# Moving the fp4 product of x's grid with its scales from VectorE to GpSimd in an attention and FFN block

## The chip, the cores and the metric

The kernel runs on the 8 cores of one Trainium2 chip. Each core takes one of the 8 batches and runs the whole block on it; no core talks to another. The metric is device time in microseconds of the slowest core. Five engines of a core work from lists of their own, each in its fixed order: TensorE (PE in the profile, its weight loads PEld), VectorE (DVE), ScalarE (ACT), GpSimd (POOL) and SyncE (SP), which here only issues DMAs. They meet only at semaphores.

## The reference

For each batch x is 1024 × 256 (float32). Its layer norm feeds two branches, and x plus both is the result:

```python
xn = _layernorm(x, axis=-1)
x = x + _L0_attn_ref(xn, W_Q, W_K, W_V, W_G, W_O, gn_weight, gn_bias) + _L0_ffn_ref(xn, w_gate, w_up, w_down)
```

The first branch is a retention layer of 8 heads of 32: queries and keys with xPos rotation, scores with a decay by distance and no softmax, a group norm per head, a SiLU gate and an output product. The second is a gated FFN (256 to 704 to 256) whose linear layers quantise both operands to fp4 in blocks of 16:

```python
def fp4_quant_dequant(x):
    xb = x.reshape(shape[:-1] + (shape[-1] // BLOCK, BLOCK))
    scale = jnp.max(jnp.abs(xb), axis=-1, keepdims=True) / 6.0
    scale = jnp.maximum(scale, jnp.float32(1e-12))
    xn = xb / scale
    idx = jnp.searchsorted(_MID, jnp.abs(xn))
    q = _GRID[idx] * jnp.sign(xn) * scale
    return q.reshape(shape)
```

The last line's product, grid value times scale of the block, for the activations x of the FFN, is the operation that the change moves.

## The kernel before, in words

A core's 1024 rows are 8 tiles of 128 rows (tile t is 0 to 7, `LAST` is 7). Weights stay in SBUF. Float32 products are made from high and low parts in float32r (`..._hi`, `..._lo`), three matmuls for one. What an engine does to a tile is cut into small functions, each with the waits that it needs, and each engine has a list of calls written out by hand: `start`, `first_step`, `second_step`, `step(i)` for i = 3 to 6, and `finish`. The opening (`start` and the first two steps) also quantises and turns the weights of the FFN (`largest`, `divide`, `difference`, `to_grid`, `rescale`, `turn`, `turn_rest`, `high_part`, `low_part`) and centres those of the attention branch (`centre_qkvg`, `qkvg_...`); what it does in which order follows from the order in which SyncE's queue issues the loads. `step(i)` works at the same time on the projections of tile i, the attention output of tile i − 1, the FFN's second half of tile i − 2, and the quantisation of tile i + 1.

The quantisation of x, tile t:
- ScalarE `normalise` makes `xn` (two buffers); VectorE `x_largest` takes `x_max` per block, `x_reciprocal` and `x_inverse` make `x_inv`; GpSimd `x_size` makes the scales `x_scale` from `x_max`.
- GpSimd `x_divide` makes `x_quot` = `xn` times `x_inv`; ScalarE `x_magnitude` writes its magnitude, raised by a large factor so that it rounds to the grid's step, to `x_magic_of(t)` (PSUM bank 7, but bank 6 for tile 0 and SBUF for tile 1).
- VectorE `x_difference` and `x_to_grid` turn both into the signed grid value, which lies in `x_magic_of(t)` again, and `x_rescale` (line 841) multiplies it with the scales into `xq`.
- TensorE `turn_x` (line 1548) transposes `xq` into PSUM bank 6; ScalarE `xq_high_part` (line 1190) and VectorE `xq_low_part` (line 859) split it; the FFN's first products `gate_up` (lines 1503 to 1505) follow.

On TensorE a step begins with `project_qk(i)`, `turn_x(i)`, then the transpositions `turn_z`, `turn_h`. On VectorE it begins with `mask_first(i - 1)`, `rope_sines(i)` (line 848, waits for `project_qk(i)`), `xq_low_part(i)`, and a few entries later come `h_inverse(i - 1)` (line 881), the low parts of h (lines 939, 945, 951) and `rope_cosines(i)` (line 853). GpSimd's list of a step begins with `h_divide(i - 1)` (line 606), which waits for `h_inverse(i - 1)`, and goes on with `rope_sum` (593), `x_size` (576), `x_divide` (581), `variance` (613), `root` (618), `y_gains` (623), `x_low_part` (586), `shift` (629), `z_sum` (635) and `gate_gain` (600). ScalarE's `h_magnitude` (1243) needs `h_divide`; `square_y` (1258) stands behind it and makes `y_sq` for VectorE's `y_variance` (909).

PSUM bank 6 serves three things in turn: the transposed `xq`, the product of keys and values that `keep_state` adds to the state (its semaphore is `kv_add`), and the scales of h.

## Time and profile before

| | |
|---|---|
| median of 3 runs | 142.82 us (142.59 to 143.28) |
| the profiled execution's own time | 142.86 us |
| its span, from the first to the last instruction of the slowest core | 141.1 us (core 7) |
| spans of the eight cores | 137.9 to 141.1 us |
| mean granted clock of TensorE | 0.988 on cores 4, 6 and 7, 1.000 on the others |
| busy share of TensorE, VectorE, ScalarE, GpSimd | 92%, 85%, 56%, 68% |
| a step (i = 3 to 6) | 13.16 us |

A profile shows one execution on the slowest core. Busy times are those of instructions with data; a matmul's record reaches beyond the start of the next, as they are pipelined. Views used here: the page's shares, the cores' spans, stretches with the busy time of each engine, timelines of one engine in order of time, groups of like instructions, and the chain of work that ended last. In a timeline the bracket at a row's end gives the time for which the engine was idle before it and what released it.

### The profile page before, as it was taken

To read this page: it belongs to the slowest core of one execution; us is meant where nothing else is said; L and a number is where in the kernel's file an instruction comes from. 1 tells how busy PE (TensorE), PEld (TensorE's weight loads), DVE (VectorE), ACT (ScalarE), POOL (GpSimd) and SP (SyncE) were. 2 spreads that over 40 slices of the span, in tenths; PEclk is the share of its full clock that TensorE was granted. 3 is DMA by queue.
4 is the path that set the end of the run, shared out by engine and by line. 5 is a ranking of instruction groups with operands and counts; after the bars stand their busy time and mean duration, and the time that the engine had idled before them with its cause. 6 is when DMAs were issued, how large, how long until landed. Compare 5 with 4: busy or idle time off the path is not lost.

```text
span 141.1 us, 3039 instructions; the slowest of 8 cores (137.9 to 141.1 us)
## 1 busy us (share of the span) xinstructions
PE 129.9 (92%) x1148; PEld 109.9 (78%) x1148; DVE 120.0 (85%) x258; ACT 78.6 (56%) x200; POOL 95.4 (68%) x113
## 2 busy tenths in 40 slices
PE   0996779999999999999999999999999999998792
PEld 0993268797788887888888888898888888886691
DVE  0288989499989879999898999889988988999881
ACT  4204895977786887627473845665553705265140
POOL 1459789488999896993777497569738853477500
PEclk9999977999999999999999999999999999999999
DMA  3799999995000000001000100010001001000002
GB/s 98 159 258 336 290 341 341 318 261 200 30 0 2 5 0 5 0 0 37 5 0 0 42 0 0 0 44 0 0 9 35 0 0 40 2 0 30 12 0 74
DMA packets 6030, 10.48 MB, mean 74 GB/s; under 512 B 640, under 2 KB 4352, under 8 KB 5888
## 3 DMA queue, kind: packets, MB, share of 16 engines
q1 hardware_dynamic: 5872, 10.23, 23.7%
q8 instruction: 9, 0.15, 0.4%
q10 hardware_dynamic: 144, 0.07, 0.2%
q14 instruction: 5, 0.04, 0.1%
HBM read 9.24 MB, written 1.05 MB: 73 GB/s over the span
## 4 chain that ended last, share of the span: by engine, by line
PE 69%; DVE 12%; DMA 8%; SPq 5%; ACT 2%; issue 2%; DVEq 0%
PE banks L1503 11%; PE banks L1505 11%; PE banks L1504 10%; DMA by_head<-const_by_head_dram 8%; PE banks L1509 6%; PE banks L1510 4%; PE banks L1589 4%; PE banks L1606 2%; PE banks L1574 2%; PE banks L1755 2%; PE banks L1677 2%; PE banks L1722 2%; SPq L430 1%; PE banks L1648 1%; PE banks L1643 1%
## 5 line engine op out<-in xcount | busy, mean ns | idle before, releaser
L1503 PE MATMUL banks<-w_gu_hi,xqT_hi 128*128 128x512 f32 (+1 forms) x48 | 18.8, 392 | 0.3 <-ACT yT L1253 0.3
L1505 PE MATMUL banks<-w_gu_hi,xqT_lo 128*128 128x512 f32 (+1 forms) x48 | 18.0, 375 | 0.0
L1504 PE MATMUL banks<-w_gu_lo,xqT_hi 128*128 128x512 f32 (+1 forms) x48 | 17.9, 372 | 0.0
L606 POOL TENSOR_TENSOR h_quot<-h,h_inv 128x704 f32<-128x704 f32 x7 | 9.7, 1392 | 11.8 <-DVE h_inv L881 11.6
L593 POOL TENSOR_TENSOR qk<-qk_cos,qk_sin 128x512 f32<-128x512 f32 x8 | 11.1, 1392 | 4.5 <-DVE qk_cos L853 4.5
L1503 PE MATMUL banks<-w_qkvg_hi,xT_hi 128*128 128x512 f32 x32 | 13.5, 420 | 0.0
L618 POOL TENSOR_TENSOR rstd<-var_eps,power 128x9 f32<-128x9 f32 x7 | 12.8, 1827 | 0.5
L1505 PE MATMUL banks<-w_qkvg_hi,xT_lo 128*128 128x512 f32 x32 | 12.6, 394 | 0.0
L1504 PE MATMUL banks<-w_qkvg_lo,xT_hi 128*128 128x512 f32 x32 | 12.5, 391 | 0.0
L1509 PE MATMUL banks<-w_dn_both,hT_hi 128*128 128x256 f32 x42 | 11.5, 297 | 0.0
L1515 PE MATMUL banks<-ident 128*128 128x128 f32 x44 | 7.6, 356 | 3.8 <-DMA ident<-const_ident_dram 3.8
L551 POOL TENSOR_TENSOR raw<-raw,w_inv 128x1024 f32<-128x1024 f32 (+2 forms) x5 | 8.1, 1629 | 4.0 <-DVE w_inv L776 3.9
L1510 PE MATMUL banks<-w_dn_both,hT_hi 128*128 128x256 f32 x42 | 10.8, 281 | 0.0
L600 POOL TENSOR_TENSOR gate_gn<-gate,gn 128x512 f32<-128x512 f32 x8 | 10.4, 1294 | 0.1
L1503 PEld LDWEIGHTS banks<-w_gu_hi,xqT_hi 128*128 128x128 f32 x48 | 9.0, 188 | 1.7 <-issue 0.7
L1515 PEld LDWEIGHTS banks<-ident 128*128 128x128 f32 x44 | 7.3, 191 | 3.8 <-DMA ident<-const_ident_dram 3.8
L1505 PEld LDWEIGHTS banks<-w_gu_hi,xqT_lo 128*128 128x128 f32 x48 | 9.0, 188 | 1.3
L1504 PEld LDWEIGHTS banks<-w_gu_lo,xqT_hi 128*128 128x128 f32 x48 | 9.1, 189 | 1.0
L848 DVE SCALAR_TENSOR_TENSOR qk_sin<-banks,rstd,waves 128x512 f32<-128x512 f32 x8 | 6.0, 748 | 3.9 <-PE banks L1505 3.9
L565 POOL TENSOR_TENSOR raw<-raw,w_scale 128x1024 f32<-128x1024 f32 (+2 forms) x5 | 8.1, 1628 | 0.4
L1509 PEld LDWEIGHTS banks<-w_dn_both,hT_hi 128*128 128x128 f32 x42 | 7.9, 188 | 0.5
L1510 PEld LDWEIGHTS banks<-w_dn_both,hT_hi 128*128 128x128 f32 x42 | 7.9, 188 | 0.3
(172 smaller groups left out, 413.0 us busy)
## 6 DMA issues: line engine op xcount, KB each, us to landing
waves<-const_waves_dram SPq DMA_DIRECT2D x1, 2304.0 KB, 15.8
x_in<-in_x_dram SPq DMA_DIRECT2D x8, 128.0 KB, 10.4
raw<-in_w_gu_dram SPq DMA_DIRECT2D x2, 512.0 KB, 9.2
xT_in<-in_xT_dram SPq DMA_DIRECT2D x8, 128.0 KB, 9.7
out_dram<-y_out SPq DMA_DIRECT2D x8, 128.0 KB, 1.8
waves<-const_waves_dram SPq DMA_DIRECT2D x2, 384.0 KB, 11.9
raw<-in_w_down_dram SPq DMA_DIRECT2D x2, 352.0 KB, 10.9
w_qkg<-in_w_qkg_dram SPq DMA_DIRECT2D x1, 512.0 KB, 9.5
```

The lines of the kernel that those rows point to most:

```text
L551: pool.tensor_tensor(blocks(raw[:, cols]), blocks(raw[:, cols]), spread(w_inv[:, at]), ALU.mult).then_inc(w_divided, 1)
L565: pool.tensor_tensor(blocks(raw[:, cols]), blocks(raw[:, cols]), spread(w_scale[:, at]), ALU.mult).then_inc(w_rounded[n], 1)
L593: pool.tensor_tensor(qk[:], qk_cos[:], qk_sin[:], ALU.add).then_inc(rope_add, 1)
L600: pool.tensor_tensor(gate_gn[:, t % 2, :, :], gate[:].unsqueeze(1).broadcast_to([P, 2, D]), gn[:], ALU.mult).then_inc(gate_scaled, 1)
L606: pool.tensor_tensor(blocks(h_quot[:]), blocks(h[:]), spread(h_inv[:]), ALU.mult).then_inc(h_divided, 1)
L618: pool.tensor_tensor(rstd[:, (t + 3) % RING, 0:1 + H], var_eps[:], power[:], ALU.pow).then_inc(rstd_ready, 1)
L1503: pe.matmul(out, hi[:, k], w_hi[:, k], start=start, stop=False)
L1504: pe.matmul(out, hi[:, k], w_lo[:, k], start=False, stop=False)
L1505: return pe.matmul(out, lo[:, k], w_hi[:, k], start=False, stop=stop)
L1509: pe.matmul(b_sum, part, both[:, 0, :], start=start, stop=False)
L1510: return pe.matmul(b_sum, part, both[:, 1, :], start=False, stop=False)
L1515: pe.transpose(b_qk[:, 0:P], ident[:], ident[:])
```

## The change

The product `x_rescale` goes from VectorE's lists to GpSimd's: in a step as the last entry, in the opening at three places. So that GpSimd finds its operands, `x_to_grid` writes the grid value to a new SBUF tile `x_grid` instead of `x_magic_of(t)`; `x_scale` gets two buffers. Three waits are new: GpSimd's `x_rescale` waits for `x_to_grid` as VectorE's did, `x_largest` waits until `x_size` of the tile before has read `x_max`, and `turn_x` waits for `keep_state` of two tiles before (`kv_add`), which the order on VectorE had ensured until now. Besides, the lists of all engines and the order of the loads are rearranged. The diff, cut to what matters for the steps, the opening's GpSimd list, the loads and the waits:

```diff
-        x_scale = sb("x_scale", [P, D // BLOCK])
+        x_scale = sb("x_scale", [P, 2, D // BLOCK])
...
+        x_grid = sb("x_grid", [P, D])
...
                 load(0)
+                load(1)
                 load(2)
-                load(1)
                 load_gate_up(0)
                 load_gate_up(1)
                 load_qk()
+                load_v()
                 load_gate_up(2)
-                load_v()
+                load_tables(0)
+                load_gains()
+                load_turned(0)
+                load(4)
+                load_by_head()
+                load_g()
...
-                load_tables(1)
-                load_turned(0)
                 load(7)
-                load_g()
-                load_by_head()
-                load_gains()
-                load_tables(0)
...
             def x_size(t):
 
                 pool.wait_ge(x_peak, t + 1)
-                pool.tensor_scalar(x_scale[:], x_max[:], 1.0 / 6.0, 1e-12, ALU.mult, ALU.max).then_inc(x_scaled, 1)
+                pool.tensor_scalar(x_scale[:, t % 2, :], x_max[:], 1.0 / 6.0, 1e-12, ALU.mult, ALU.max).then_inc(x_scaled, 1)
+
+            def x_rescale(t):
+
+                pool.wait_ge(x_gridded, t + 1)
+                pool.wait_ge(x_scaled, t + 1)
+                pool.tensor_tensor(blocks(xq[:]), blocks(x_grid[:]), spread(x_scale[:, t % 2, :]), ALU.mult).then_inc(x_quant, 1)
...
                 divide(1)
                 rescale(0)
+                size(1)
+                size(2)
+                x_rescale(0)
                 divide(2)
-                size(1)
+                x_size(1)
+                x_divide(1)
                 rescale(1)
                 x_low_part(0)
-                size(2)
-                x_divide(1)
                 rescale(2)
                 divide(3)
-                x_size(1)
                 size(3)
                 rope_sum(0)
+                x_rescale(1)
                 divide(4)
                 x_low_part(1)
...
                 rope_sum(1)
-                x_size(2)
                 rescale(4)
                 variance(0)
                 x_divide(2)
                 root(0)
                 y_gains(0)
+                x_size(2)
                 x_low_part(3)
+                shift(3)
+                x_rescale(2)
                 z_sum(0)
...
                 h_divide(i - 1)
                 rope_sum(i)
-                x_size(i + 1)
                 x_divide(i + 1)
                 variance(i - 1)
+                x_size(i + 1)
                 root(i - 1)
-                y_gains(i - 1)
                 if exists(i + 2):
                     x_low_part(i + 2)
+                y_gains(i - 1)
+                gate_gain(i)
                 if exists(i + 2):
                     shift(i + 2)
                 z_sum(i - 1)
-                gate_gain(i)
+                x_rescale(i + 1)
...
             def x_largest(t):
 
                 dve.wait_ge(x_normed, t + 1)
+                if t >= 1:
+                    dve.wait_ge(x_scaled, t)
...
-                dve.scalar_tensor_tensor(x_magic_of(t), x_magic_of(t), LEAST, x_quot[:], ALU.max, ALU.subtract).then_inc(x_gridded, 1)
-
-            def x_rescale(t):
-
-                dve.wait_ge(x_gridded, t + 1)
-                dve.wait_ge(x_scaled, t + 1)
-                dve.tensor_tensor(blocks(xq[:]), blocks(x_magic_of(t)), spread(x_scale[:]), ALU.mult).then_inc(x_quant, 1)
+                dve.scalar_tensor_tensor(x_grid[:], x_magic_of(t), LEAST, x_quot[:], ALU.max, ALU.subtract).then_inc(x_gridded, 1)
...
                 x_largest(i + 1)
+                residual(i - 3)
                 x_reciprocal(i + 1)
-                residual(i - 3)
                 z_low_part(i - 2)
                 h_inverse(i - 1)
+                rope_cosines(i)
                 h_low_part0(i - 2, b_hT, hT_hi, hT_lo)
                 h_low_part2(i - 2, b_hT, hT_hi, hT_lo)
                 h_low_part1(i - 2, b_hT, hT_hi, hT_lo)
-                rope_cosines(i)
+                y_variance(i - 1)
+                h_size(i - 1)
+                x_inverse(i + 1)
                 h_difference(i - 1)
-                x_inverse(i + 1)
-                y_variance(i - 1)
                 h_to_grid(i - 1)
-                h_size(i - 1)
                 h_rescale(i - 1)
                 h_products(i)
                 h_largest(i)
                 x_difference(i + 1)
+                keep_state(i - 1)
                 y_product(i - 1)
+                h_reciprocal(i)
                 x_to_grid(i + 1)
-                keep_state(i - 1)
-                h_reciprocal(i)
                 mask_last(i)
-                x_rescale(i + 1)
...
                 h_difference_last()
+                h_low_part2(LAST - 1, b_hT_next, hT_hi, hT_lo)
                 h_to_grid_last()
                 y_variance(LAST)
-                h_low_part2(LAST - 1, b_hT_next, hT_hi, hT_lo)
                 h_low_part1(LAST - 1, b_hT_next, hT_hi, hT_lo)
...
                 xq_high_part(i)
+                if exists(i + 2):
+                    x_mean(i + 2)
                 h_high_part0(i - 2, b_hT, hT_hi)
-                h_high_part1(i - 2, b_hT, hT_hi)
                 z_high_part(i - 2)
                 copy_y(i - 1)
-                if exists(i + 2):
-                    x_mean(i + 2)
+                h_high_part1(i - 2, b_hT, hT_hi)
                 if exists(i + 2):
                     x_variance(i + 2)
+                if exists(i + 2):
+                    x_high_part(i + 2)
                 h_magnitude(i - 1)
                 square_y(i - 1)
+                silu_gates(i)
                 x_magnitude(i + 1)
-                silu_gates(i)
                 copy_keys(i)
                 gate_and_values(i)
-                if exists(i + 2):
-                    x_high_part(i + 2)
+                h_again(i - 1)
                 if exists(i + 2):
                     normalise(i + 2)
-                h_again(i - 1)
...
                 if t == 2:
                     pe.wait_ge(w_low, 9)
+                if t >= 2:
+                    pe.wait_ge(kv_add, t - 1)
...
                 gate_up(0, 2, gu_c_ready)
                 turn_y(1)
                 gate_up(1, 2, gu_b_ready)
+                down_first(0)
                 gate_up(2, 2, gu_a_ready)
...
                 turn_x(i)
+                project_out_low(i - 3)
                 turn_z(i - 2)
                 turn_h(i - 2)
-                project_out_low(i - 3)
...
                 down_last(i - 2)
+                project_out_high(i - 2)
                 score(i)
-                project_out_high(i - 2)
```

## Rows read from the trace of the kernel before

**Rows 1.** The page: busy us (share of the span) xinstructions.

```profile
PE 129.9 (92%) x1148; PEld 109.9 (78%) x1148; DVE 120.0 (85%) x258; ACT 78.6 (56%) x200; POOL 95.4 (68%) x113
```

**Rows 2.** The cores: span, mean granted TensorE clock.

```profile
core 1: 139.3 us, clock 1.000
...
core 7: 141.1 us, clock 0.988
```

**Rows 3.** One of the four steps: length, then busy us of each engine.

```profile
86.66:99.82 13.16, 13.16 (x136) 11.39 (x135) 12.14 (x29) 7.63 (x22) 9.26 (x11) 1.00 0.04 12
```

**Rows 4.** TensorE's timeline in step 5: start us, us, instruction.

```profile
89.55 0.38 PE L1548 MATMUL banks<-ident,xq 128*128 128x128 f32 x2
...
94.05 0.47 PE L1503 MATMUL banks<-w_gu_hi,xqT_hi 128*128 128x512 f32 x1
```

**Rows 5.** GpSimd's timeline, end of step 4 and head of step 5.

```profile
86.97 0.73 POOL L586 TENSOR_TENSOR xT_lo<-xT_in,xT_hi 128x256 fp32r<-128x256 f32 x1 [0.74 <-ACT xT_hi L1218]
...
88.84 1.30 POOL L600 TENSOR_TENSOR gate_gn<-gate,gn 128x512 f32<-128x512 f32 x1
92.29 1.39 POOL L606 TENSOR_TENSOR h_quot<-h,h_inv 128x704 f32<-128x704 f32 x1 [2.15 <-DVE h_inv L881]
94.19 1.30 POOL L593 TENSOR_TENSOR qk<-qk_cos,qk_sin 128x512 f32<-128x512 f32 x1 [0.51 <-DVE qk_cos L853]
95.58 0.28 POOL L576 TENSOR_SCALAR x_scale<-x_max 128x16 f32<-128x16 f32 x1
95.94 0.63 POOL L581 TENSOR_TENSOR x_quot<-xn,x_inv 128x256 f32<-128x256 f32 x1
...
96.88 1.82 POOL L618 TENSOR_TENSOR rstd<-var_eps,power 128x9 f32<-128x9 f32 x1
```

**Rows 6.** VectorE's timeline, the same stretch.

```profile
88.35 0.41 DVE L841 TENSOR_TENSOR xq<-banks,x_scale 128x256 f32<-128x256 f32 x1
...
90.42 0.41 DVE L859 TENSOR_TENSOR xqT_lo<-banks,xqT_hi 128x256 fp32r<-128x256 f32 x1
...
92.04 0.18 DVE L881 TENSOR_SCALAR h_inv<-h_rec 128x44 f32<-128x44 f32 x1
...
93.03 0.42 DVE L951 TENSOR_TENSOR hT_lo<-banks,hT_hi 128x256 fp32r<-128x256 f32 x1
93.37 0.74 DVE L853 SCALAR_TENSOR_TENSOR qk_cos<-banks,rstd,waves 128x512 f32<-128x512 f32 x1
...
95.44 0.41 DVE L909 TENSOR_REDUCE moments<-y_sq 128x8 f32<-128x256 f32 x1
```

**Rows 7.** ScalarE's timeline, the same stretch.

```profile
89.97 0.38 ACT L1190 ACTIVATE xqT_hi<-banks 128x256 fp32r<-128x256 f32 x1 [1.12 <-PE banks L1548]
...
94.42 0.37 ACT L1258 ACTIVATE y_sq<-banks 128x256 f32<-128x256 f32 x1
```

**Rows 8.** Groups of like instructions: busy us, mean ns | idle before.

```profile
L841 DVE TENSOR_TENSOR xq<-banks,x_scale 128x256 f32<-128x256 f32 x7 | 2.9, 407 | 0.0
...
L581 POOL TENSOR_TENSOR x_quot<-xn,x_inv 128x256 f32<-128x256 f32 x8 | 5.0, 624 | 0.5
```

**Rows 9.** A stretch of the opening: TensorE's clock and GB/s stand last.

```profile
20.00:22.00 2.00, 2.00 (x7) 1.77 (x8) 1.35 (x4) 1.42 (x3) 1.85 (x2) 0.50 1.05 367
```

**Rows 10.** The chain that ended last, opening: start us, us, what.

```profile
8.18 11.02 DMA by_head<-const_by_head_dram
```

**Rows 11.** TensorE's timeline in the opening.

```profile
35.48 1.14 PE L1589 MATMUL banks<-qT,kT 32*128 32x128 f32 x16 [0.28 <-DVE h L866]
...
49.80 0.38 PE L1548 MATMUL banks<-ident,xq 128*128 128x128 f32 x2
...
53.31 0.41 PE L1503 MATMUL banks<-w_gu_hi,xqT_hi 128*128 128x384 f32 x1 [0.28 <-ACT yT L1253]
```

**Rows 12.** GpSimd's timeline in the opening.

```profile
47.13 0.62 POOL L623 TENSOR_TENSOR y_gain<-gate_gn,rstd 128x256 f32<-128x256 f32 x1
```

**Rows 13.** TensorE's timeline in the tail.

```profile
132.67 0.50 PE L1670 MATMUL banks<-w_dn_both,hT_lo 128*128 128x256 f32 x2 [0.86 <-DVE hT_lo L951]
```

More of the change, by code:

```diff
@@ L664, in first_step @@
                 rescale(3)
+                x_low_part(2)
                 gate_gain(0)
-                x_low_part(2)
                 size(4)
@@ L675, in first_step, with second_step @@
                 y_gains(0)
+                x_size(2)
                 x_low_part(3)
+                shift(3)
+                x_rescale(2)
                 z_sum(0)
-                shift(3)
                 gate_gain(1)
                 out_low_parts()
-            def second_step():
                 h_divide(1)
-                rope_sum(2)
                 x_size(3)
                 x_divide(3)
+            def second_step():
+                rope_sum(2)
                 variance(1)
                 root(1)
+                y_gains(1)
+                x_rescale(3)
+                x_low_part(4)
                 shift(4)
-                y_gains(1)
-                x_low_part(4)
                 z_sum(1)
@@ L1028, in first_step, with second_step @@
                 x_difference(2)
+                y_product(0)
                 x_to_grid(2)
-                x_rescale(2)
-                h_largest(1)
-                y_product(0)
                 mask_last(1)
                 mask_first(1)
-                xq_low_part(2)
+                h_largest(1)
                 rope_sines(2)
                 h_reciprocal(1)
-                h_inverse(1)
-            def second_step():
-                h_low_part2(0, b_hT, hT_hi, hT_lo)
+                xq_low_part(2)
                 x_largest(3)
                 h_low_part1(0, b_hT, hT_hi, hT_lo)
+                h_inverse(1)
+                h_low_part0(0, b_hT, hT_hi, hT_lo)
+                h_low_part2(0, b_hT, hT_hi, hT_lo)
+            def second_step():
                 z_low_part(0)
-                h_low_part0(0, b_hT, hT_hi, hT_lo)
                 x_reciprocal(3)
                 rope_cosines(2)
+                x_inverse(3)
                 h_size(1)
-                x_inverse(3)
                 h_difference(1)
@@ L1053, in second_step @@
                 y_variance(1)
+                x_difference(3)
+                x_to_grid(3)
+                h_products(2)
+                h_largest(2)
+                y_product(1)
                 h_rescale(1)
-                h_products(2)
-                x_difference(3)
-                h_largest(2)
-                x_to_grid(3)
+                h_reciprocal(2)
+                mask_last(2)
                 keep_state(1)
-                y_product(1)
-                h_reciprocal(2)
-                x_rescale(3)
-                mask_last(2)
             def step(i):
@@ L1146, in finish @@
                 h_to_grid(LAST - 1)
+                h_size(LAST - 1)
                 y_variance(LAST - 1)
-                h_size(LAST - 1)
+                keep_state(LAST - 1)
                 h_rescale(LAST - 1)
-                keep_state(LAST - 1)
                 h_products(LAST)
@@ L1376, in start @@
                 qkvg_low_part(2)
+                x_high_part(1)
                 low_part(2)
                 low_part(3)
+                x_high_part(2)
                 high_part(4)
+                normalise(2)
                 low_part(4)
                 low_part(5)
-                x_high_part(1)
                 magnitude(3)
-                x_mean(3)
                 silu_gates(0)
@@ L1878, in finish @@
                 down_middle(LAST - 2)
+                score(LAST)
                 down_last(LAST - 2)
-                score(LAST)
                 turn_h(LAST - 1, b_hT_next)
```

125 lines of the change are left out of this document (60 added, 65 removed).

## The prediction

> **What bounds the kernel now.** I read the page's busy shares first: TensorE 92%, VectorE 85%, GpSimd 68% [rows 1]. Then the cores: core 7 sets the time at 141.1 us, core 1 takes 139.3 at full clock [rows 2]. An average says little here, because the program has an opening in which the weights are quantised, four equal steps, and a tail; so I cut the trace at the steps. Each of the four lasts 13.16 us, and TensorE is busy for all of it, VectorE for 12.14, GpSimd for 9.26 [rows 3]. In a step the limit is therefore TensorE's own work; 0.41 us less of VectorE's work shortens nothing there by itself. What a step can lose is a wait of TensorE, and the one place where the change touches what TensorE waits for is `turn_x`, which transposes `xq`. So I read the timelines of the four engines around one `turn_x`, that of tile 5 at 89.55 [rows 4 to 7], and then the few waits of TensorE in the opening and the tail.
>
> **The product itself.** Removed: eight products on VectorE, 0.407 us each; added: eight on GpSimd [rows 8]. No row of before has this product on GpSimd; the nearest is `x_divide`, the same form (256 columns, two tensors in SBUF, one spread over blocks of 16), at 0.624 us. I take 0.62. Bounds: not under 0.41, what VectorE took; not over 0.73, GpSimd's `xT_lo` of the same width [rows 5]. `x_to_grid` writes SBUF instead of PSUM; `x_difference` already does this, on the same engine and width, and the difference is put at nothing, at most 0.1 us on an engine with 1.0 us to spare in a step [rows 3].
> The Trainium skill's "GPSIMD Engine Reference", section "Engine selection", speaks against the move: an elementwise operation of two inputs belongs on VectorE, GpSimd is about twice as slow. The trace has 0.624 against 0.407, a factor of 1.5 [rows 8]. By the page the product would take an estimated 0.81 us instead of 0.62, and the total below would be about 0.6 us higher.
>
> **A step, before.** VectorE's product for tile 5 runs 88.35 to 88.76 [rows 6]; `turn_x` starts at 89.55 [rows 4]: 0.79 us to spare. GpSimd ends its list of that step with `gate_gain`, 88.84 to 90.14 [rows 5]: already 0.59 after the start of `turn_x`, harmless, as nothing at the head of TensorE's next step needs it.
>
> **A step, after.** The product is now the last entry of that GpSimd list. When is it over? I go through the list against the rows of before.
> 1. `h_divide` starts at 92.29, behind `h_inverse`, which ends at 92.22 [rows 5, 6]. `h_inverse` has not moved relative to `xq_low_part`, so this stays.
> 2. `rope_sum` waited 0.51 for `rope_cosines`, at 93.37 on VectorE [rows 5, 6]. These now follow `h_inverse` directly, so `rope_sum` ends near 95.0 instead of 95.49.
> 3. `x_divide` comes next, and `x_size` (0.28 plus its hand-over) goes behind `variance`. But `x_inverse` now stands behind `y_variance`, which needs `y_sq`, ended 94.79 on ScalarE [rows 7]. ScalarE's work ahead of it (`x_mean`, `x_high_part` and others) changes places but still fits into the time until `h_divide` ends at 93.68. Add `y_variance`, 0.41 [rows 6], and the two short operations `h_size` and `x_inverse`, together an estimated 0.7 with the hand-overs: `x_divide` starts near 95.6, not 95.94. This is as much earlier as `x_size` now takes behind it, so `root` still starts at 96.88 [rows 5].
> 4. Behind `root` the wait of 0.74 for `xT_hi` goes [rows 5], as ScalarE makes `xT_hi` much earlier. The rest is the same work in another order, plus 0.62 for the product.
> So the product ends at 90.14 − 0.74 + 0.62 = 90.02 in the place of tile 5. With a hand-over of 0.07 (from 92.22 to 92.29) `turn_x` starts at 90.09, 0.54 late, with TensorE idle before it.
> This does not heal in the next step. `turn_x` releases `xqT_hi` on ScalarE (89.97), that `xq_low_part` on VectorE (90.42), and in VectorE's fixed order `h_inverse` stands 1.62 behind it and starts GpSimd's list [rows 6, 7]. So `turn_x` of a tile, ScalarE, VectorE, GpSimd's whole list and `turn_x` of the next tile form a ring of 13.16 + 0.54 = 13.70 us, longer than TensorE's own 13.16. The ring closes in steps 3, 4 and 5. In step 6 the list has no `x_low_part` (0.73) and no `shift`, about 1.1 shorter with hand-overs, and the ring is below 13.16. Hence 3 × 0.54 = 1.6 us.
> Bounds: if `x_divide` starts right behind `rope_sum` at 95.0, the whole list is 0.6 earlier and the wait 0; if `y_sq` is 0.4 later, the wait is 0.95 and the three give 2.9.
> The new wait of `turn_x` on `kv_add` costs nothing, as `keep_state` stands in VectorE's list ahead of the `x_to_grid` that the product needs. The wait of `x_largest` on `x_size` of the tile before is covered by most of a step. Another small term: `h_low_part1`, now behind `rope_cosines`, starts near 93.7 instead of 93.03 and ends at 94.1, while the second `gate_up` starts at 94.05 [rows 4, 6]: 0.1, hidden by the wait in steps 3 to 5, open in step 6. I add 0.1.
>
> **The opening.** SyncE issues the same loads in another order. `by_head` keeps its place; the third part of `w_qkg` (256 KB) goes from directly ahead of it to directly behind. `by_head` was the last that the opening's chain waited for, at 19.2 us [rows 10]; at the 367 GB/s that were moving [rows 9] this means up to 0.7 later for the product that needs both. TensorE has more work put ahead of that wait, so I put this at 0, with 0.7 as the bound.
> GpSimd is 93% busy there [rows 9], and three products are added. The first falls between pieces of weight work that TensorE meets later. Gain: VectorE comes 0.4 earlier to `h_products(0)`, which takes away TensorE's wait of 0.28 at 35.48 [rows 11]. Loss: the third product stands behind `root`, `y_gains`, `x_size`, `x_low_part`, `shift`. `y_gains(0)` started at 47.13 [rows 12] and depends on the last weight part, which does not come earlier; from there 0.62 + 0.28 + 0.73 + 0.62 [rows 5, 8, 12] and an estimated 0.6 for `shift` and the hand-overs bring the product's end to 50.0. `turn_x` of tile 2 was at 49.80 [rows 11], and with the 0.28 gained would be at 49.5: it waits 0.5. Then `gate_up` for tile 2 waited 0.28 for `yT` at 53.31 [rows 11]; with `down_first` put behind it TensorE arrives earlier and `yT` comes only a little earlier: I add 0.1. Opening: −0.28 + 0.5 + 0.1 = +0.3, from −0.6 (both waits of 0.28 gone, none new) to +1.3 (0.5 + 0.1 + 0.7 and no gain).
> The clock: from 20 to 22 us core 7 is granted half, 1.2 of 2.4 GHz [rows 9], after waits of TensorE for weights and for `by_head`. Core 1, at full clock throughout, takes 1.8 us less [rows 2]. TensorE still waits there, so I leave it.
>
> **The tail.** `h_low_part2` moves up between two operations that wait for each other; `h_low_part1`, for which TensorE waited 0.86 at 132.67 [rows 13], comes about 0.2 earlier. −0.2, from −0.5 to 0.
>
> **Sum**, against the profiled execution's 142.86 us (its span 141.1 and 1.8 around it; the median of the runs, 142.82, is the same for this purpose): 142.86 + 1.6 + 0.1 + 0.3 − 0.2 = 144.7 us.
>
> **Rivals.**
> *GpSimd's list is in time.* TensorE stays full in the steps. For: the list needs to be only 0.54 shorter, GpSimd is idle 3.9 us of each step [rows 3], and the wait for `x_inv` is worked out, not read. Against: that idle time lies ahead of `h_inverse`, where the list can't use it. Its place is `x_divide`; it decides when this starts by 95.05. Then 1.6 goes, and the opening decides: 142.86 − 0.2 and −0.6 to +0.5 gives 142.0 to 143.2, likeliest 142.9. This is the rival that does not end slower, and also the case in which the move buys nothing because VectorE was not the limit.
> *The half-clock stretch goes away.* The slowest core falls to core 1's level: 1.8 less; with the ring 142.9, without it 141.1. For: core 1 runs the same program and has none. Against: the order still leaves TensorE waiting there, and it takes one core of eight that falls.
> *The opening slips.* The product or the load order puts GpSimd's weight work late, and each transposition of weights with it: the opening's upper bound, and the ring with 0.8 per step, as for a product of 0.81, twice VectorE's: 142.86 + 2.4 + 1.3 − 0.2 = 146.4; likeliest 146.0. For: GpSimd is 93% busy there [rows 9]. Against: most of what TensorE waits for at that time is data, not GpSimd.
>
> **Chances.** Ring as sized (143.7 to 145.5): 0.50. List in time: 0.27, of it 0.16 within 0.5%, 0.11 faster. Half-clock stretch gone: 0.09, of it 0.05 within, 0.04 faster. Opening slips: 0.14. A difference under 0.5% (0.7 us) can't be told from none on this kernel. Faster 0.15, same 0.21, slower 0.64. The range of 142.0 to 146.0 leaves out about 0.05 below and 0.07 above. As it holds cases of both signs: the likeliest alone is 143.7 to 145.5.
>
> **What the profile would show.** Right: in steps 3 to 5 `turn_x` is preceded by idle time of TensorE, about 0.5, released by GpSimd's product; the distance of two `turn_x` is 13.7 three times, and 13.2 for the last; GpSimd's product takes 0.62 and starts with no wait behind `z_sum`. Wrong: TensorE dense and 13.16 per step (the ring is shorter than worked out), `turn_x` released by `keep_state`, or `x_divide` not waiting for `x_inv`. For the opening: `turn_x` of tile 2 waiting for the product, and no wait at `score` of tile 0. What would make the prediction wrong most easily is ScalarE: if `y_sq` comes at another time than 94.8 relative to this step, the ring changes by as much.

## The result: 3.3% slower than before

| | before | after |
|---|---|---|
| median of the compared runs | 142.99 us (142.59 to 143.28) | 147.85 us (147.56 to 148.01) |
| the profiled execution's own time | 142.86 us | 148.01 us |
| its span, slowest core | 141.1 us (core 7) | 146.2 us (core 6) |
| `turn_x` of tile 3 starts, slowest core | 63.23 us | 66.75 us |
| from there to `turn_x` of tile 7 | 52.90 us | 53.65 us |
| from there to the end | 24.97 us | 25.80 us |

The ratio is 1.033, 95% interval 1.029 to 1.037. Three slower executions of the kernel after, in which one die took over 1% longer than the other or the time was over 1.5% above the fastest, are left out of it. The forecast was 144.7 us with a range of 142.0 to 146.0, so the direction was right and the size was not: 5.15 us more where 1.8 were forecast. The table's last three rows give 5.10 of it: 3.52 in the opening, 0.75 in the steps, 0.83 in the tail. The forecast had 0.3, 1.7 and −0.2.

### The profile page after: what moved, and what is told of

Same layout as the page of the kernel before. It is cut to its first block, busy times and chain, and to the rows that moved or that the text cites. A ratio compares the mean times of both kernels' runs of the same rounds, so it can differ in the third digit from the quotient of the medians.

```text
span 146.2 us, 3051 instructions; the slowest of 8 cores (142.8 to 146.2 us)
## 1 busy us (share of the span) xinstructions
PE 132.1 (90%) x1148; PEld 109.6 (75%) x1148; DVE 118.7 (81%) x250; ACT 77.9 (53%) x200; POOL 99.5 (68%) x121
## 4 chain that ended last, share of the span: by engine, by line
PE 56%; POOL 17%; DVE 11%; issue 5%; DMA 4%; ACT 3%; POOLq 2%; SPq 1%; DVEq 0%
PE banks L1506 9%; PE banks L1508 9%; PE banks L1507 9%; PE banks L1512 4%; DMA x_in<-in_x_dram 4%; PE banks L1513 4%; POOL raw L552 3%; POOL raw L566 2%; PE banks L1594 2%; POOL qk L600 2%; PE banks L1611 2%; PE banks L1553 2%; PE banks L1760 2%; POOLq L98 2%; PE banks L1579 1%
## 5 line engine op out<-in xcount | busy, mean ns | idle before, releaser
L613 POOL TENSOR_TENSOR h_quot<-h,h_inv 128x704 f32<-128x704 f32 x7 | 9.7, 1391 | 13.9 <-DVE h_inv L889 13.7
L1209 ACT ACTIVATE silu<-banks 128x512 f32<-128x512 f32 x8 | 4.8, 596 | 14.9 <-PE banks L1508 14.9
L1518 PE MATMUL banks<-ident 128*128 128x128 f32 x44 | 7.1, 340 | 3.7 <-DMA ident<-const_ident_dram 3.7
L1518 PEld LDWEIGHTS banks<-ident 128*128 128x128 f32 x44 | 6.8, 182 | 3.7 <-DMA ident<-const_ident_dram 3.7
L1512 PEld LDWEIGHTS banks<-w_dn_both,hT_hi 128*128 128x128 f32 x42 | 7.9, 188 | 0.5
```

Source lines behind the costliest of these rows:

```text
L613: pool.tensor_tensor(blocks(h_quot[:]), blocks(h[:]), spread(h_inv[:]), ALU.mult).then_inc(h_divided, 1)
L1512: pe.matmul(b_sum, part, both[:, 0, :], start=start, stop=False)
L1518: pe.transpose(b_qk[:, 0:P], ident[:], ident[:])
```

## The profile after

The page, busy time and share of each engine, and the clock granted to TensorE in 40 slices of the span:

```profile
PE 132.1 (90%) x1148; PEld 109.6 (75%) x1148; DVE 118.7 (81%) x250; ACT 77.9 (53%) x200; POOL 99.5 (68%) x121
...
PEclk9999955999999999999999999999999999999999
```

Against [rows 1] VectorE lost 1.3 us of work and four points of its share (81%), GpSimd gained 4.1 us; TensorE's share fell from 92% to 90% because the span grew. The clock row has two slices at half, near 20 us. The cores (span, mean granted clock):

```profile
core 3: 143.6 us, clock 1.000
...
core 5: 142.8 us, clock 1.000
core 6: 146.2 us, clock 0.977
```

In [rows 2] a core at full clock took 139.3 us, core 7 with its half-clock stretch 141.1. Now the two cores at full clock take 142.8 and 143.6 us, and core 6 has lost another 2.6. The five cores of before at full clock took 137.9 to 139.3, so most of the loss is there without the clock. Core 6's stretch at 1.2 of 2.4 GHz (length, busy times of the engines, then granted clock, DMA share, GB/s):

```profile
18.00:25.50 7.50, 5.72 (x21) 4.90 (x22) 5.55 (x8) 4.68 (x11) 6.03 (x7) 0.54 1.07 319
```

A mean of 0.54 over 7.5 us is 6.9 us at half clock, twice what core 7 had before (0.57 over the 4 us from 19 to 23): two such stretches, one behind the other. Half of that is lost: 3.4 us against 1.7.

TensorE's timeline on core 6, with its idle time in the bracket:

```profile
18.71 0.69 PE L1553 MATMUL banks<-ident,xq 128*128 128x128 f32 x2 [0.94 <-POOL xq L583]
...
21.43 1.19 PE L1755 MATMUL banks<-by_head,w_v 128*128 128x128 f32 x4 [1.07 <-ACT w_v L1319]
...
52.61 0.44 PE L1553 MATMUL banks<-ident,xq 128*128 128x128 f32 x2 [0.35 <-POOL xq L583]
...
55.47 0.42 PE L1506 MATMUL banks<-w_gu_hi,xqT_hi 128*128 128x384 f32 x1 [0.47 <-ACT yT L1256]
...
57.13 0.41 PE L1631 MATMUL banks<-ident,yT 128*128 128x128 f32 x2 [0.38 <-DVE zT_lo L965]
```

The wait of 0.28 at `score` [rows 11] is gone, as forecast, and `turn_x` of tile 2 waits for GpSimd, as forecast (0.35; 0.5 was expected). But the first two rows were not in the forecast: `turn_x` of tile 0 waits 0.94 for its product, and the product with `by_head` another 1.07 for ScalarE's `centre_v(1)`. GpSimd and then ScalarE at that place:

```profile
17.03 0.93 POOL L559 TENSOR_SCALAR w_scale<-w_max 128x64 f32<-128x64 f32 x2
18.04 0.62 POOL L583 TENSOR_TENSOR xq<-x_grid,x_scale 128x256 f32<-128x256 f32 x1
18.62 1.94 POOL L552 TENSOR_TENSOR raw<-raw,w_inv 128x1024 f32<-128x1024 f32 x1
```

```profile
20.40 0.49 ACT L1302 ACTIVATE w_gu_lo<-banks 128x384 fp32r<-128x384 f32 x1 [1.82 <-PE banks L1738]
20.78 0.50 ACT L1319 ACTIVATE w_v<-w_v,v_mean 128x256 f32<-128x256 f32 x1
```

The product stands behind `size(1)` and `size(2)` (the row of 0.93). It is not later than VectorE's was: in the kernel before, on core 7, GpSimd's weight work ahead of it ends at the same time (16.94 us, here 16.93), and the product ended at 19.17, here at 18.66.

```profile
18.75 0.42 DVE L841 TENSOR_TENSOR xq<-banks,x_scale 128x256 f32<-128x256 f32 x1
```

What has changed is when TensorE asks for it: `turn_x(0)` stood behind `turn_rest(0)` and `turn(1)`, now it stands ahead of them. On TensorE `turn_rest(0)` now stands behind `turn_x(0)`, ScalarE's `low_part(0)` (20.40) waits for it, and `centre_v(1)` (20.78) stands behind that. One product that TensorE's list meets too early makes a chain over three engines, and the clock falls inside it.

Later in the opening, GpSimd and VectorE on the same core:

```profile
40.10 1.39 POOL L613 TENSOR_TENSOR h_quot<-h,h_inv 128x704 f32<-128x704 f32 x1
42.91 1.87 POOL L600 TENSOR_TENSOR qk<-qk_cos,qk_sin 128x512 f32<-128x512 f32 x1 [1.42 <-DVE qk_cos L861]
...
51.93 0.62 POOL L583 TENSOR_TENSOR xq<-x_grid,x_scale 128x256 f32<-128x256 f32 x1
```

```profile
39.69 0.23 DVE L889 TENSOR_SCALAR h_inv<-h_rec 128x44 f32<-128x44 f32 x1
...
40.17 1.35 DVE L839 TENSOR_SCALAR x_inv<-x_rec 128x16 f32<-128x16 f32 x1
```

`x_inverse(2)` (16 columns, 40.17) takes 1.35 us; `h_inv` ahead of it, with 44 columns, takes 0.23. It runs from just after the start of GpSimd's `h_divide(0)` (40.10 to 41.49) to its end. In the kernel before, with the same neighbours on VectorE, it takes 0.17 and starts 0.10 ahead of `h_divide(0)` (core 0). `rope_sum(1)` behind it waits 1.42, and with it everything down to the third product (51.93).

The steps, TensorE's `turn_x` of tile 5 and GpSimd ahead of it:

```profile
93.48 0.44 PE L1553 MATMUL banks<-ident,xq 128*128 128x128 f32 x2
```

```profile
92.80 0.62 POOL L583 TENSOR_TENSOR xq<-x_grid,x_scale 128x256 f32<-128x256 f32 x1
```

Against [rows 4, 5] this is the kind of picture that was forecast: the product takes 0.62 with no wait ahead of it, ends 0.06 before `turn_x`, and `turn_x` starts 0.13 after it could have (the last matmul ahead of it starts at 93.12, and these follow each other by 0.23). About 0.5 of idle time was expected there. Distances of two `turn_x`: 13.32, 13.41, 13.41 and 13.51 us, before 13.16 three times and 13.42. 13.7 three times and 13.2 for the last were forecast, though the last was 13.42 before.

The tail, VectorE, GpSimd and TensorE:

```profile
136.87 0.88 DVE L1117 TENSOR_TENSOR hq<-h_grid,h_scale_last 128x704 f32<-128x704 f16 x1
...
139.38 0.43 DVE L1128 TENSOR_TENSOR y_part<-y_gain,rstd 128x256 f32<-128x256 f32 x1 [1.30 <-POOL rstd L737]
```

```profile
136.91 2.36 POOL L737 TENSOR_TENSOR rstd<-var_eps,power 128x8 f32<-128x8 f32 x1
```

```profile
137.00 0.50 PE L1675 MATMUL banks<-w_dn_both,hT_lo 128*128 128x256 f32 x2 [0.74 <-DVE hT_lo L959]
...
140.53 0.44 PE L1638 MATMUL banks<-ident,z 128*128 128x128 f32 x2 [0.29 <-DVE z L1134]
```

The wait for `hT_lo` became shorter, 0.74 after 0.86 [rows 13], as forecast. But GpSimd's last `rstd` takes 2.36 us; before it took 1.67, starting 0.27 ahead of VectorE's product `hq`, whose operands both lie in SBUF:

```profile
132.26 1.67 POOL L725 TENSOR_TENSOR rstd<-var_eps,power 128x8 f32<-128x8 f32 x1
```

```profile
132.53 0.88 DVE L1114 TENSOR_TENSOR hq<-h_grid,h_scale_last 128x704 f32<-128x704 f16 x1
```

Now `hq` starts first, by 0.04 us, because `h_low_part2` moved ahead of `h_to_grid_last`, so that only `h_low_part1` is left between `y_variance`, for which `rstd` waits, and `hq`. The profiles of all runs below agree on every core: where `hq` starts 0.04 to 0.05 us ahead, `rstd` takes 2.36 or 2.37, and where `rstd` starts 0.26 to 0.29 ahead, 1.67. `y_part` waits 1.30 for `rstd` (before 0.28), and the last `turn_z` waits for it.

## The experiments

All ratios are to the kernel before, run on the same chip, with 95% intervals. The first theory was that the reordered lists of the opening cost the time; the rival, that the product on GpSimd does.

### Only the lists, only the move

The product back on VectorE, all else as changed:

```diff
 # GpSimd: x_rescale(t) out of every list
 # VectorE, start
                 difference(1)
+                x_rescale(0)
                 to_grid(1)
```

> The kernel after with the product alone back on VectorE, at the places where x_to_grid stands; all other lists, the loads and x_grid in SBUF stay as changed. Order theory (most of the 5 us comes from the reordered lists of the opening): the waits for GpSimd's product go (0.9 at turn_x of tile 0, 0.35 at that of tile 2, 0.25 in each of three steps), the rest stays: about 146.0 us, still 2% slower than before. Product theory (it is the product on GpSimd that costs, and the lists follow): back at 142.9 us. If VectorE has become the limit in the new order: no gain, 147.9 us.

Measured 1.045 (1.042 to 1.049): slower still, which neither theory said. On its slowest core, VectorE and then TensorE:

```profile
18.37 1.31 DVE L844 TENSOR_TENSOR xq<-x_grid,x_scale 128x256 f32<-128x256 f32 x1
```

```profile
19.74 0.69 PE L1553 MATMUL banks<-ident,xq 128*128 128x128 f32 x2 [2.58 <-DVE xq L844]
```

The product with both operands in SBUF takes 1.31 us where it took 0.41 with the grid in PSUM [rows 8]; it stands beside GpSimd's `divide(2)`, which runs from 17.47 to 19.40, and ends 0.28 behind it. The operands alone are not the reason, as the last of the eight products takes 0.41 with the same ones. `turn_x` of tile 0 waits 2.58, and in the profile every core is at half clock for two stretches. In the steps the distance of two `turn_x` is 13.23 to 13.27 us instead of 13.32 and 13.41, so there the product on GpSimd does cost 0.1 to 0.2 each; the tail stays at 25.8. For the opening, what matters is not the engine but whether the first product is there when TensorE asks for it. The move alone, in the lists of before, showed the same:

```diff
 # GpSimd, start
                 rescale(0)
                 divide(2)
                 size(1)
+                x_rescale(0)
...
 # GpSimd, step
+                x_rescale(i + 1)
                 gate_gain(i)
```

In the second form only the place of the first product differs:

```diff
                 rescale(0)
+                x_rescale(0)
                 divide(2)
                 size(1)
-                x_rescale(0)
```

> The kernel before with the product alone on GpSimd (grid in SBUF, two buffers of scales, the new waits); all other lists and the loads as before, the product of a step ahead of gate_gain. Order theory: 142.9 us, within 0.5% of before, and the steps stay at 13.16 us, as the product then ends before TensorE wants it. Product theory: GpSimd's weight work in the opening slips by three products and TensorE with it, 145 us or more.

> As the run with the move alone, with one entry of GpSimd's list at another place: the first product ahead of divide(2) (1.94 us) instead of behind it and size(1). Place theory (what costs is that TensorE waits for the first product before 20 us, 2.1 us by itself, and the half clock that follows on every core): the wait at turn_x of tile 0 goes, the half-clock stretches are as rare as before, and the time is within 0.5% of before, ratio 0.995 to 1.005. Product theory (three more products on GpSimd in the opening cost by themselves, wherever they stand): still 1.5% or more slower.

First form 1.0215 (1.019 to 1.025), second 1.0024 (0.999 to 1.005). One entry of 0.62 us at two places of a list differs by 2.7 us. In the first form the product waits behind `divide(2)`:

```profile
20.64 0.69 PE L1553 MATMUL banks<-ident,xq 128*128 128x128 f32 x2 [2.09 <-POOL xq L583]
```

In the second it runs from 16.37 to 16.99 on core 2 and `turn_x`, at 17.46, does not wait. So the product theory falls, and the move costs next to nothing when its first product has a good place.

### The head of the opening and the clock

One run took TensorE's and ScalarE's order back, the other moved GpSimd's product:

```diff
                 turn(0)
+                turn_rest(0)
                 qkvg_rest_of(0)
-                turn_x(0)
                 turn(1)
-                turn_rest(0)
+                turn_x(0)
...
+                centre_v(1)
                 low_part(0)
-                centre_v(1)
```

```diff
                 rescale(0)
+                x_rescale(0)
                 size(1)
                 size(2)
-                x_rescale(0)
```

> The kernel after with two places of the opening as before: turn_rest(0) ahead of turn_x(0) on TensorE, centre_v(1) ahead of low_part(0) on ScalarE. Order theory: by_head's product no longer stands behind the first product of x, the opening is 1.5 us shorter, 146.4 us, and 145 if a stretch at half clock goes with it. Product theory: turn_x(0) still waits for GpSimd and the weight work behind it is as late as in the kernel after: 147.9 us.

> The kernel after with the first product directly behind rescale(0), ahead of size(1) and size(2). Place theory: turn_x of tile 0 no longer waits 0.93, by_head's product comes 0.9 earlier, fewer cores fall to half clock: 1 to 2.5 us less, ratio 1.015 to 1.026. Rival (by_head's product waits for centre_v(1) behind low_part(0) whatever turn_x does, and the clock falls there): the time stays, ratio 1.030 or more.

Measured 1.022 (1.017 to 1.027) and 1.026 (1.021 to 1.030). Each removes one link of the chain and gives 1.1 and 0.7%; the interval of the second just meets that of the kernel after. Of the compared executions' cores a third had two half-clock stretches in the kernel after; here none and one in eight had. The gain of the first run lies there: on its cores at full clock `turn_x` of tile 1 starts at 33.3 to 33.9 us, in the kernel after at 33.3 and 34.1, and on cores 2 and 5 TensorE now waits 1.52 and 1.19 for `w_gu_hi` (below). To test the clock by itself, TensorE was kept busy while it waited:

```diff
+            def fill(n):
+                for _ in range(n):
+                    pe.transpose(bank[5][:, 0:P], ident[:], ident[:])
...
 # the kernel after
+                fill(4)
                 turn(0)
                 qkvg_rest_of(0)
+                fill(9)
                 turn_x(0)
...
+                fill(9)
                 centre_qkvg(2)
...
 # the kernel before
+                fill(4)
                 turn(0)
+                fill(5)
                 turn_rest(0)
                 turn(1)
+                fill(3)
                 turn_x(0)
```

> The kernel after with 22 transpositions of the identity into an unused PSUM bank, which do nothing but keep TensorE busy in three of its waits: 4 ahead of turn(0), 9 ahead of turn_x(0), 9 ahead of the first product with by_head. Clock theory (TensorE's idle time before 20 us is what brings the half clock on): no core shows half clock between 13 and 26 us, the slowest core falls to the level of the cores at full clock, 143 us of span, 2.5 to 3.4 us less, ratio 1.010 to 1.016. Rival (the half clock has another cause, the transfers or the other engines): stretches as in the kernel after, ratio 1.033.

> The kernel before with 12 such transpositions: 4 ahead of turn(0), 5 ahead of turn_rest(0), 3 ahead of turn_x(0). Clock theory: the one half-clock stretch that three cores have goes, the slowest core falls to about 139.5 us of span, 1 to 1.8 us less, ratio 0.988 to 0.993: faster than both kernels. Rival (another cause): no difference, ratio 1.000, or slower by the transpositions that do not fit into the waits.

Before with them: 0.991 (0.988 to 0.994), **faster than both kernels**: 63 of 64 cores of the compared executions at full clock, where three of eight had a stretch in the profile of before. Its slowest core in the profile:

```profile
core 5: 140.1 us, clock 1.000
```

After with them: 1.032 (1.027 to 1.038), no gain, although 34 of 40 cores keep full clock. On the slowest, ScalarE and then TensorE:

```profile
27.94 0.42 ACT L1221 ACTIVATE xT_hi<-xT_in 128x256 fp32r<-128x256 f32 x1 [2.93 <-DMA xT_in<-in_xT_dram]
```

```profile
30.18 0.90 PE L1743 MATMUL banks<-w_gu_hi,ident_neg 128*128 128x512 f32 x2 [2.63 <-ACT w_gu_hi L1296]
```

ScalarE waits 2.93 for the load of turned tile 1, as the new list has `x_high_part(1)` ahead of `low_part(2)`, and `w_gu_hi` behind it makes TensorE wait 2.63; three more cores wait 0.50 to 1.04 there. The kernel after has this wait already: 2.26 on core 1 (146.1 us, nearly the slowest), 1.75 and 0.23 on the two cores at full clock, none on the five whose half-clock stretch lies behind 18 us, which come too late to meet it. So the clock theory holds for the clock and missed the time: the clock follows TensorE's idle time, but in the new order the next wait takes its place. Idle time alone does not decide it: cores 3 and 5 of the kernel after have the waits of 0.9 and 1.07 and keep full clock.

### The collision of VectorE and GpSimd

```diff
                 h_reciprocal(0)
+                x_inverse(2)
...
                 xq_low_part(1)
-                x_inverse(2)
```

> The kernel after with one entry of VectorE moved: x_inverse(2) ahead of h_inverse(0), so that it can't run beside GpSimd's h_divide(0). Order theory, with the collision of the two engines as its second part: x_inverse takes 0.17 us again instead of 1.26, rope_sum(1) no longer waits 1.4, turn_x of tile 2 comes about 1.1 earlier, 146.8 us. Rival: the long x_inverse is a wait that something else sets, and the time stays at 147.9.

`x_inverse(2)` takes 0.16 us, as foreseen, and from `turn_x` of tile 1 to that of tile 2 it is 15.2 us instead of 16.0; before, 15.0. The ratio is 1.030 (1.027 to 1.034), not clear of the 1.033 of the kernel after; on cores at full clock the spans are 141.1 to 142.5 us instead of 142.8 and 143.6.

### Repairs that moved the wait

The first of four runs moves two entries of ScalarE:

```diff
-                x_high_part(1)
                 low_part(2)
                 low_part(3)
-                x_high_part(2)
...
                 low_part(5)
+                x_high_part(1)
...
                 xq_high_part(1)
+                x_high_part(2)
```

The second adds the repairs shown so far and, in the second step, `down_first(0)` ahead of `gate_up(0, 2)` on TensorE and `z_low_part(0)` earlier on VectorE. The third adds this and the old `finish` of TensorE, VectorE and ScalarE:

```diff
                 gate_gain(i)
+                x_rescale(i + 1)
                 if exists(i + 2):
                     shift(i + 2)
                 z_sum(i - 1)
-                x_rescale(i + 1)
```

The fourth adds the transpositions, as in the kernel before.

> The kernel after with x_high_part(1) and x_high_part(2) of ScalarE back behind low_part(5) and xq_high_part(1). Blocking theory (ScalarE waits there for the load of turned tile 1, and w_gu_hi behind it keeps TensorE waiting 0.2 to 2.6 us): the wait at turn_rest for w_gu_hi goes on every core. By itself this is worth at most 0.9 us, as the cores with two half-clock stretches come too late to wait there and one of them mostly sets the time: ratio 1.025 to 1.032. Rival (only VectorE and GpSimd make the opening longer): unchanged, 1.033, and turn_rest waits for something else.

> The kernel after with five repairs in the opening: first product ahead of size(1), turn_rest(0) and centre_v(1) as before, x_high_part(1) and (2) late, x_inverse(2) early, and in the second step down_first(0) ahead of gate_up(0, 2), z_low_part(0) earlier. The product stays on GpSimd, the loads, the steps and the tail stay as changed. Opening theory: turn_x of tile 3 comes as in the kernel before, within 0.5 us on cores at full clock, and what is left is the steps (0.5 to 0.8) and the tail (0.8): ratio 1.008 to 1.012. Rival (the order of the loads, or three products more on GpSimd, keep the opening long): 1.018 or more.

> As the one with the opening repaired, and besides the product of a step directly behind gate_gain, ahead of shift and z_sum, and the lists of the tail of TensorE, VectorE and ScalarE as before. Place theory: the steps take 13.16 to 13.24 us, the tail loses its waits, ratio 0.997 to 1.003, with the product on GpSimd and the changed loads. Rival (the move costs in the steps wherever it stands): steps stay at 13.4, ratio 1.006 or more.

> As the one with all repaired, and 12 transpositions of the identity in TensorE's waits as in the kernel before with them: 4 ahead of turn(0), 5 ahead of turn_rest(0), 3 ahead of turn_x(0). Clock theory: as there, no half clock in the opening, ratio 0.988 to 0.993. If VectorE's 0.4 us per tile are worth anything: below 0.988. If neither: 1.000.

Measured: 1.037 (1.033 to 1.041), 1.038 (1.033 to 1.044), 1.026 (1.021 to 1.030), 1.021 (1.018 to 1.025). In the first, the wait of TensorE for `w_gu_hi` is gone, as foreseen, and the time is not shorter; the repairs of the opening only moved the waits. GpSimd and then TensorE of the second, core 2:

```profile
36.34 0.75 POOL L593 TENSOR_TENSOR xT_lo<-xT_in,xT_hi 128x256 fp32r<-128x256 f32 x1 [1.68 <-ACT xT_hi L1221]
```

```profile
54.79 0.39 PE L1512 MATMUL banks<-w_dn_both,hT_hi 128*128 128x256 f32 x1 [1.39 <-ACT w_dn_both L1307]
```

`x_low_part(2)`, which the new list of GpSimd has ahead of `gate_gain(0)` and `h_divide(0)`, now waits 1.68 for the part that was moved back on ScalarE, and `down_first(0)` waits 1.39 for `clear_low_half`, which the new list has later. So none of the four came out at the time expected of the opening theory: an entry moved back alone does not meet the lists it came from. What the third run undoes in addition did work: a step 13.24 instead of 13.41 us, and from the last `turn_x` to the end 25.0 instead of 25.8; GpSimd's last `rstd` takes 1.67 again.

### Opening against the rest, and the loads alone

The kernel was cut at step 3: lists of one side as changed, of the other as before (with the move). The third run changes only the order of the loads.

> Opening and loads as in the kernel before (with the move alone, the first product ahead of divide(2)); the lists of step(i) and finish of all engines as changed. Opening theory (of the 3.3% some 2.3 lie in the lists and loads of the opening, some 1.0 in steps and tail): 0.17 to 0.25 in each of three steps, 0.85 in the tail, ratio 1.008 to 1.012. Rival (the new step lists cost the most and the opening only shifts the time): 1.02 or more.

> The other half: opening and loads as changed, the lists of step(i) and finish as before, the product of a step ahead of gate_gain. Opening theory: the steps take 13.16 to 13.24 us, from the last turn_x to the end it is 25.0 us again, the opening's 3 us and the second half-clock stretch stay: ratio 1.021 to 1.027. Rival: below 1.015.

> The kernel before with nothing but the new order of the loads. Place theory: the lists of before meet the new order late or early: load_g comes behind by_head, turned tile 1 and the tables move, the wait for by_head on TensorE grows by up to 0.7 and with it the half clock; ratio 1.000 to 1.012. Rival (the order of the loads is hidden behind the weight work): 0.998 to 1.003. Second rival (the loads carry most of the opening's 3 us): 1.015 or more.

Steps and tail alone: 1.013 (1.009 to 1.017). Opening and loads alone: 1.026 (1.023 to 1.030). Loads alone: 1.001 (0.997 to 1.004). The two halves add up to 3.9% where the whole is 3.3%, so the shares are rough: about two thirds of the loss lie in the opening, as in the table above (3.52 of 5.10), and none in the loads by themselves. The new lists with the old order of the loads were not run, so what the late turned tile 1 costs them is open.

### Where the tiles lie

In the runs so far with the tile `x_grid` a step in which TensorE does not wait takes 13.20 to 13.27 us, in those without it 13.16 (with one exception, 13.20). Three runs ask why, and what the move is worth at full clock: the move alone (second form) with `fill(4)`, `fill(5)` and `fill(3)`; the kernel before with nothing but two unused tiles; and the first again with `x_scale` and `x_grid` allocated behind `y_out`.

```diff
         x_scale = sb("x_scale", [P, D // BLOCK])
+        pad_scale = sb("pad_scale", [P, D // BLOCK])
...
+        pad_grid = sb("pad_grid", [P, D])
         xq = sb("xq", [P, D])
```

> The move alone with the first product ahead of divide(2), and the 12 transpositions of the identity in TensorE's waits that made the kernel before faster (0.991). Clock theory with the move worth nothing: 0.988 to 0.994, the same as without the move. If VectorE's 0.4 us per tile were worth anything on the path: below 0.986.

> The kernel before with two unused SBUF tiles, 64 and 1,024 bytes per partition, where the change enlarges x_scale and adds x_grid, so that every tile allocated behind them lies as in the kernels with the move; no instruction changes. Layout theory (the step of 13.23 us in every run with x_grid, against 13.16 in every run without, comes from where the tiles lie): steps of 13.23 to 13.25 us, ratio 1.002 to 1.006. Rival (it comes from the moved product or from the grid's writes to SBUF): steps of 13.16 us, ratio 1.000.

> As the run with the move alone and the 12 transpositions (0.9974), with x_grid and the scales allocated behind all other tiles, so that these lie as in the kernel before. Layout theory: steps of 13.16 us again, and the time of the kernel before with the transpositions, ratio 0.988 to 0.994. Rival (the moved product itself slows TensorE): steps of 13.23 us and 0.997 as before. If the move were worth something by itself: below 0.988.

Measured 0.997 (0.995 to 1.000), above what was expected of the move with the transpositions; 1.001 (0.998 to 1.004); and 0.9945 (0.992 to 0.997). The time of the pad alone can't be told from none, but its trace is clear: with no instruction changed, the steps take 13.20 to 13.24 us instead of 13.16. TensorE's groups with the low part of the weights, core 1, steps only (busy us, mean ns), first before, then with the pad:

```profile
L1504 PE MATMUL banks<-w_gu_lo,xqT_hi 128*128 128x512 f32 x16 | 6.2, 388 | 0.0
```

```profile
L1506 PE MATMUL banks<-w_gu_lo,xqT_hi 128*128 128x512 f32 x16 | 6.3, 395 | 0.0
```

With the tiles at the end (last run) the first step is 13.15 or 13.16 again on seven of the eight cores, the others 13.18 to 13.24, so this is not the whole of it. That run is still not faster than the kernel before with the same transpositions (0.991), so the move gains nothing even where TensorE keeps its clock; whether it costs 0.3%, the intervals don't settle.

## Why the forecast was wrong, step by step

That the time went up as forecast is luck for the most part: 1.7 of the 1.8 us forecast lay in the steps, where 0.75 were found, and 3.52 of the 5.15 measured lie in the opening, for which 0.3 were forecast.

- **The product itself** was right: 0.62 us, not the estimated 0.81 by the Trainium skill's "GPSIMD Engine Reference".
- **The ring in the steps** was the right mechanism, and its size was off. The term "3 × 0.54" came out at 0.16 + 0.25 + 0.25. About 0.07 of each is there without the ring, as the steps with the product back on VectorE show (13.23 to 13.27). The stretch from `root` to the end of the product takes 6.14 us instead of 6.30, and `h_divide` starts 2.66 after `turn_x` instead of 2.74; the rest of the chain, `rope_sum` with no wait and `x_divide` waiting for `x_inv`, was as worked out. In step 6 0.09 are left where 0.1 was forecast, but not shown to be for the reason given (`h_low_part1`): with the product alone moved, in the old lists, this distance is already 13.44 to 13.50 instead of 13.42.
- **The opening** is the step that failed: "The first falls between pieces of weight work that TensorE meets later." TensorE meets the first product at once, 0.94 late, and the chain behind it (`turn_rest(0)`, `low_part(0)`, `centre_v(1)`) was never followed, because the prediction did not walk through the reordered heads of TensorE's and ScalarE's lists. The working that `y_gains(0)` keeps its time failed too: it starts 2.4 us later on a core at full clock (46.23 on core 5, before 43.81 on core 0). 1.4 of that are there at `h_divide(0)`, from what comes ahead; the rest comes behind it, where the long `x_inverse` stands. The forecast's own terms there held: 0.28 gone at `score`, 0.35 instead of 0.5 at `turn_x` of tile 2, 0.19 instead of 0.1 at `gate_up`; together they are 0.26 of the 3.52. From `turn_x` of tile 2 to that of tile 3, 0.7 us are lost; two waits of TensorE name it, but the one repair that was tried moved them, so this part is argued and not shown. The rival "the opening slips" named the place, but not the chain: behind 17 us TensorE on core 6 waits for no weight work of GpSimd's.
- **The loads** at 0 were right for the order of the loads by itself (1.001).
- **The clock**, left as it was, was wrong: the new waits come at 18 to 21 us, where three cores fell already before. The rival about the clock was put on one side only, as a stretch that goes away; a second stretch was not among the cases. On the slowest core it took 1.7 us more.
- **The tail** had the wrong sign: −0.2 forecast, +0.83 measured. Its reason was right (0.86 became 0.74), but the same move of `h_low_part2` brought `hq` ahead of GpSimd's `rstd`.

## What to carry to other kernels

Walk a reordered list entry by entry from the first one on, on every engine, before pricing the steps: a short operation is worth what stands behind it. Here one entry of 0.62 us, two places later, cost a wait of 2.09 us, more half clock, and 2.7 us in all. Before moving an operand from PSUM to SBUF or an entry past another, look at what GpSimd runs at that moment. Where TensorE waits at the start of a kernel, a few idle transpositions can be worth more than a better list (0.9% in the kernel before, nothing in the kernel after).

## What the hardware showed

- VectorE and GpSimd blocked each other three times: `x_inverse` 1.35 instead of 0.17, a product of two SBUF operands 1.31 instead of 0.41 with one in PSUM, and GpSimd's `rstd` 2.36 instead of 1.67 when VectorE's `hq` was 0.04 us ahead. The Trainium skill's "SBUF — State Buffer", section "Who interferes with whom", says that a VectorE instruction with two SBUF inputs contends with a GpSimd instruction that reads SBUF, and that `tensor_scalar` can take the shared ports too; these rows agree.
- In the profiles of the kernels before and after, nine cores fell to 1.2 GHz: eight between 17 and 21 us, after two or three waits of 0.2 to 1.5 us with matmuls in between, one at 13 us after a wait of 2.59. Other cores with such waits kept 2.4. Transpositions without any use in those waits kept 97 of 104 cores at 2.4.
- 1,088 bytes per partition of unused SBUF ahead of the operands made a step 0.04 to 0.08 us longer, the 512-column matmuls with the low weight part 388 to 395 ns. Why is open.
